# Eight fused layers on one core: boundary work moved into the statistics blocks, and VectorE normalizing two pairs ahead

**Profiler page.** The page is one execution under the profiler, slowest core; times in us unless marked ns, Lnnn a source line. Parts: engine busy times, 40 slices in busy tenths (PEclk is TensorE's granted clock), DMA queues, the critical chain, the costliest instruction groups (busy, mean ns, idle before and its releaser), DMA issues. The chain is left out here.

```text
span 1689.6 us, 32001 instructions
## 1 busy us (share of the span) xinstructions
PE 1217.6 (72%) x8040; PEld 856.1 (51%) x8041; DVE 1000.8 (59%) x2404; ACT 703.0 (42%) x1377; POOL 653.5 (39%) x832
## 2 busy tenths in 40 slices
PE   2995459998848859957599867499551489898820
PEld 1664337675525524336477555377440257676610
DVE  4894433324759953995388624488548645555444
ACT  2883123432338854755188611388410013333200
POOL 2782032213637710310177510377300016555376
PEclk9997569998869979968799956599855599889855
DMA  4332032213611110021111000334310004435443
GB/s 129 114 117 92 32 100 66 62 56 100 184 34 38 35 57 0 0 69 38 33 38 37 13 12 1 119 135 147 144 51 0 19 15 130 124 117 129 98 125 109
DMA packets 108087, 123.32 MB, mean 73 GB/s; under 512 B 19331, under 2 KB 94956, under 8 KB 106604
## 3 DMA queue, kind: packets, MB, share of 16 engines
q1 hardware_dynamic: 96588, 85.71, 16.1%
q0 software_dynamic: 11136, 30.42, 7.0%
q10 hardware_dynamic: 288, 6.29, 0.9%
HBM read 89.85 MB, written 32.51 MB: 72 GB/s over the span
## 5 line engine op out<-in xcount | busy, mean ns | idle before, releaser
L349 POOL TENSOR_TENSOR a_t<-a_t,a_mx 128x512 f32<-128x512 f32 x256 | 267.2, 1050 | 121.7 <-DVE a_mx L367 115.1
L361 DVE TENSOR_TENSOR a_t<-a_ps,a_bias 128x512 f32<-128x512 f32 x256 | 169.5, 683 | 51.2 <-PE a_ps L493 47.3
L1372 PE MATMUL f_re_ps<-f_w_in,f_re_xT 128*128 x544 | 189.3, 473 | 0.0
L509 PE MATMUL a_ps<-ident,a_p 128*128 128x128 f32 x1024 | 169.7, 289 | 22.5 <-ACT a_p L445 12.3
L437 ACT ACTIVATE a_pT<-a_ps 128x512 f32<-128x512 f32 x256 | 152.7, 597 | 47.4 <-PE a_ps L509 46.8
L445 ACT ACTIVATE a_p<-a_t 128x512 f32<-128x512 f32 x256 | 160.3, 628 | 27.2 <-POOL a_t L349 26.5
L367 DVE TENSOR_REDUCE a_mx<-a_t 128x4 f32<-128x512 f32 x256 | 170.2, 676 | 0.0
L509 PEld LDWEIGHTS a_ps<-ident,a_p 128*128 128x128 f32 x1024 | 109.6, 143 | 87.3 <-issue 73.9
L1255 POOL DMA_INDIRECT f_re_xg<-f_rows_in,f_re_index x136 | 131.4, 966 | 57.8 <-issue 57.7
L1306 DVE TENSOR_TENSOR f_re_hin<-f_re_ps,f_bias 128x256 f32<-128x256 f32 (+1 forms) x136 | 68.5, 503 | 122.8 <-PE f_re_ps L1372 117.8
L1381 PE MATMUL f_re_ps<-f_w_out,f_re_hT 128*128 x512 | 136.3, 387 | 0.0
(11 more groups left out here) (305 smaller groups left out, 2283.8 us busy)
## 6 DMA issues: line engine op xcount, KB each, us to landing
f_rows_out<-f_re_y SPq DMA_DIRECT2D x136, 128.0 KB, 1.7
f_w_out<-in_L_w SPq DMA_DIRECT2D x16, 512.0 KB, 5.5
f_w_in<-in_L_w SPq DMA_DIRECT2D x8, 1024.0 KB, 5.2
a_kM<-in_ctxT SPq DMA_DIRECT2D x256, 16.0 KB, 1.7
a_vraw<-in_ctx SPq DMA_DIRECT2D x32, 128.0 KB, 2.1
f_w_in<-in_L_w SPq DMA_DIRECT2D x8, 512.0 KB, 4.0
f_rows_in<-f_np_xn SPq DMA_DIRECT2D x16, 256.0 KB, 2.1
a_kM<-a_KT SPq DMA_DIRECT2D x256, 16.0 KB, 1.7
```

The costliest lines, as they stand in the source:

```text
L349: nc.gpsimd.tensor_tensor(tc_, tc_, mx[:, c, :].unsqueeze(2).to_broadcast([P, T4, P]), ALU.subtract)\
L361: nc.vector.tensor_tensor(t_sb[:, c, :].rearrange("p (t s) -> p t s", t=T4), ps_s[:, c, :].rearrange("p (t s) -> p t s", t=T4), b.unsqueez ...
L509: last = nc.tensor.transpose(ps_t[turned_in(u, c)][:, t * P:(t + 1) * P], p_sb[:, c, t * P:(t + 1) * P], ident[:, :])
L1372: last = nc.tensor.matmul(PS[:, 2 + u, 0:FG], xT[:, u, d, :], w_in[:, one(expert(1)), d, :].rearrange("p o n -> p (o n)"), start=(d == 0), ...
```

**Timings so far.**

| | before |
|---|---|
| median of three runs | 1696.18 us (1687.78 to 1696.44) |
| profiled execution: its own time | 1691.36 us |
| span in the profile | 1689.6 us |
| granted TensorE clock | 0.826 |
| TensorE matmul busy | 1217.6 us (72%) |
| VectorE busy | 1000.8 us (59%) |
| ScalarE busy | 703.0 us (42%) |
| GpSimd busy | 653.5 us (39%) |

**Computes.**

```python
x = x + _L0_xattn_ref(ctx_1024, ctx_1024, _layernorm(x), mask_qk, W_out, b_out)      # a0: 16 heads of 16, integer mask
x = x + _L0_ffn_ref(_layernorm(x), router_w, w1, b1, w2, b2)                         # f0: 8 experts, top 2
x = x + _L1_xattn_ref(_layernorm(x), ctx_1024, ctx_1024, mask_bool, mask_bool)       # a1: no projections
x = x + _L1_ffn_ref(_layernorm(x), w_gate, w_up, w_down)                             # f1: quantized, gated
x = x + _L2_xattn_ref(_layernorm(x), ctx_1024, ctx_1024, Wq, bq, Wo, bo)             # a2: causal
x = x + _L2_ffn_ref(_layernorm(x), base_w, base_b, lora_A, lora_B, router_w, router_b)  # f2: low rank, 8 ways
x = x + _L3_xattn_ref(_layernorm(x), ctx_1024, ctx_1024, mask_k, Wq, bq, Wk, bk, Wv, bv, Wo, bo)  # a3
x = x + _L3_ffn_ref(_layernorm(x), gw, gb, w1, b1, ..., sb2)                         # f3: 32 experts, top 4, one shared
```

```python
def _layernorm(x, axis=-1, eps=1e-05):
    m = jnp.mean(x, axis=axis, keepdims=True)
    v = jnp.var(x, axis=axis, keepdims=True)
    return (x - m) / jnp.sqrt(v + eps)
```

**Modification.**

- The semaphores of a pool are not cleared when its scope ends. They are kept until the next `norm_statistics`, where GpSimd clears them after its memsets; those after the last one are not cleared.
- In `norm_statistics` SyncE no longer waits for GpSimd's memsets ahead of the loads (f2 keeps that wait).
- The keys and values of the first two batches of each attention are issued by SyncE in the statistics block, behind the loads and the memsets.
- VectorE prepares the mask bias (`prepare`) at the end of the statistics block, behind a wait for the loads; its own block goes.
- The first bias of f0 and f3 is loaded in eight parts during `assign_slots`, no longer as one broadcast by ScalarE in the statistics block.
- In `norm_and_product` VectorE normalizes pairs 0 and 1 first, and then pair i+2 before it reads the products of pair i; before it normalized pair i+1 there.

```diff
     def sem(self, name):
-        self.sems.append(self.stack.enter_context(self.nc.semaphore(f"{self.layer}_{name}")))
+        self.sems.append(self.held.enter_context(self.nc.semaphore(f"{self.layer}_{name}")))
         return self.sems[-1]
 
-    def clear(self):
-        if self.sems:
-            with self.nc.Block() as block:
-
-                @block.gpsimd
-                def _(pool):
-                    for s in self.sems:
-                        pool.sem_clear(s)
+    def retire(self):
+        RETIRED.append(self)
...
-def norm_statistics(nc, layer, X, raw, mean, rstd, scale, loads, zeros=(), ones=(), bias_load=None, fresh=False):
+def norm_statistics(nc, layer, X, raw, mean, rstd, scale, loads, zeros=(), ones=(), fresh=False, fill_first=False, first_keys=None, last=None):
+    used = list(RETIRED)
+    RETIRED.clear()
     with ExitStack() as stack:
+        for pool_used in used:
+            stack.callback(pool_used.held.close)
...
                     nc.gpsimd.memset(z, 1.0).then_inc(filled, 1)
+                for pool_used in used:
+                    for sem in pool_used.sems:
+                        pool.sem_clear(sem)
                 if zeros or ones:
                     pool.wait_ge(filled, len(zeros) + len(ones))
 
             @block.sync
             def _(sp):
-                if zeros or ones:
+                if fill_first:
                     sp.wait_ge(filled, len(zeros) + len(ones))
                 for dst, src in loads:
                     sp.dma_start(dst, src).then_inc(loaded, 16)
+                if first_keys is not None:
+                    sp.wait_ge(filled, len(zeros) + len(ones))
+                    first_keys(sp)
                 if loads:
                     sp.wait_ge(loaded, 16 * len(loads))
...
                 c.do(nc.vector.scalar_tensor_tensor(rstd[:, :], t[3][:, :], float(scale), t[0][:, :], ALU.mult, ALU.mult))
+                if last is not None:
+                    if loads:
+                        dve.wait_ge(loaded, 16 * len(loads))
+                    last(c)
 
             @block.scalar
             def _(act):
-                if bias_load is not None:
-                    bias_sb, bias, bias_in = bias_load
-                    act.dma_start(bias_sb[:, :, :].rearrange("p e f -> p (e f)"), bias.partition_broadcast(P)).then_inc(bias_in, 16)
                 act.wait_ge(var_ready, 1)
...
+        def first_keys(sp):
+            load(sp, 0, 0)
+            load(sp, 1, 1)
+
+        norm_statistics(nc, layer, X, raw, mean, rstd, 1.0 if proj else scale, loads, zeros, ones, fresh=fresh,
+                        first_keys=first_keys, last=prepare)
...
-                load(0, 0)
-                load(1, 1)
                 load_experts(0)
...
-                def run(i, u, ahead, now):
-                    if ahead:
-                        k, w = i + 1, 1 - u
-                        if later(k, 2):
-                            dve.wait_ge(x_done, k - 1)
-                            if rows_out is not None:
-                                dve.wait_ge(out_stored[w], 8 * (k - w))
...
+                def normalize(k, w, first=False):
+                    if not first:
+                        dve.wait_ge(x_done, k - 1)
+                        if rows_out is not None:
+                            dve.wait_ge(out_stored[w], 8 * (k - w))
+                    for g in range(G):
+                        last = nc.vector.tensor_scalar(xn[:, w, g, :], row(X, G * k + g), col(mean, G * k + g), col(rstd, G * k + g),
+                                                       ALU.subtract, ALU.mult)
+                    last.then_inc(xn_ready, 1)
...
+                normalize(0, 0, first=True)
+                normalize(1, 1, first=True)
+                with dve.Fori(0, STEPS // 2 - 1) as j:
+                    for u in range(2):
+                        normalize(2 * j + 2 + u, u)
+                        read(2 * j + u, u)
+                read(STEPS - 2, 0)
+                read(STEPS - 1, 1)
...
+            @block.sync
+            def _(sp):
+                G = E // 8
+                N = bias_sb.shape[2]
+                for g in range(8):
+                    if g >= 2:
+                        sp.wait_ge(entered, 2 * g - 3)
+                    sp.dma_start(bias_sb[:, G * g:G * (g + 1), :].rearrange("p e f -> p (e f)"), bias[G * N * g:G * N * (g + 1)].partition_broadcast(P))\
+                      .then_inc(bias_in, 16)
...
-                dve.wait_ge(bias_in, 16)
+                dve.wait_ge(bias_in, 128)
```

More of the change, by code:

```diff
@@ L67, in __init__ @@
     def __init__(self, nc, stack, layer):
-        self.nc, self.stack, self.layer, self.sems = nc, stack, layer, []
-        stack.callback(self.clear)
+        self.nc, self.stack, self.layer = nc, stack, layer
+        self.held = ExitStack()
+        self.sems = []
+        stack.callback(self.retire)
     def sb(self, name, shape, dtype=F32):
@@ L74, in sem @@
     def sem(self, name):
-        self.sems.append(self.stack.enter_context(self.nc.semaphore(f"{self.layer}_{name}")))
+        self.sems.append(self.held.enter_context(self.nc.semaphore(f"{self.layer}_{name}")))
         return self.sems[-1]
-    def clear(self):
-        if self.sems:
-            with self.nc.Block() as block:
-                @block.gpsimd
-                def _(pool):
-                    for s in self.sems:
-                        pool.sem_clear(s)
+    def retire(self):
+        RETIRED.append(self)
+RETIRED = []
 def constants(nc, x_dram, X, ident, below):
@@ L223, in attention @@
                       (mask_q[:, :], mask[1])]
-        norm_statistics(nc, layer, X, raw, mean, rstd, 1.0 if proj else scale, loads, zeros, ones, fresh=fresh)
         PS = stack.enter_context(nc.psum_tensor(f"{layer}_ps", [P, 8, 512], F32))
@@ L232, in attention @@
         half_b = PS[:, 7, D:2 * D]
-        prepared = m.sem("prepared")
         ctx_in = [m.sem("ctx_in0"), m.sem("ctx_in1")]
@@ L244, in attention @@
         LAST = B - 1
[L247 to L275, removed]
         def turned_in(u, c):
@@ L298, in landed, with prepare, body, load @@
             return 16 * DMAS * ((k - w) // 2 + 1) if known(i) else 8 * DMAS * (k - w) + 16 * DMAS
+        def prepare(c):
+            c.do(nc.vector.scalar_tensor_tensor(nmr[:, :], mean[:, :], -1.0, rstd[:, :], ALU.mult, ALU.mult))
+            if mask_kind in ("int_qk", "int_k"):
+                c.do(nc.vector.tensor_scalar(bias[:, :, :], mask_in[:, :, :], 0.0, MASKED, ALU.is_equal, ALU.mult))
+            elif mask_kind == "causal":
+                c.do(nc.vector.tensor_scalar(bias[:, 0, :], below[:, :], 0.0, MASKED, ALU.is_equal, ALU.mult))
+            else:
+                c.do(nc.vector.tensor_scalar(inv[:, :], below[:, :], -999999.0, None, ALU.mult))
+                c.do(nc.vector.tensor_tensor(bias[:, :, :], mask_in[:, :, :], inv[:, :].unsqueeze(1).to_broadcast([P, B, P]), ALU.mult))
+                c.do(nc.vector.tensor_copy(qm[:, :], mask_q[:, :]))
+            if proj:
+                c.do(nc.vector.tensor_scalar(bqs[:, :], bq_sb[:, :], scale, None, ALU.mult))
+        def body(engine, run):
+            run(-2, 0)
+            run(-1, 1)
+            run(0, 0)
+            run(1, 1)
+            with engine.Fori(1, (B - 2) // 2) as j:
+                run(2 * j, 0)
+                run(2 * j + 1, 1)
+            run(LAST - 1, 0)
+            run(LAST, 1)
+            run(LAST + 1, 0)
+        def load(sp, k, w):
+            if not known(k) or k >= 2:
+                sp.wait_ge(s_done, T4 * (k - 1))
+                sp.wait_ge(v_ready, k - 1)
+            for g in range(HT):
+                sp.dma_start(kM[g * DH:(g + 1) * DH, w, :, g % 2, :], ctxT[one(k), :, :].rearrange("o (t h r) s -> h (o r) t s", t=KD, r=DH)[g])\
+                  .then_inc(ctx_in[w], 16)
+            sp.dma_start(vraw[:, w, :], ctx[one(k), :, :].rearrange("o s d -> (o s) d")).then_inc(ctx_in[w], 16)
+        def first_keys(sp):
[3 more added lines that the diff above has]
+                        first_keys=first_keys, last=prepare)
         with nc.Block() as block:
@@ L303, in _ @@
             def _(sp):
[L304 to L311, removed]
                 def load_experts(j):
@@ L318, in load_experts @@
                         sp.dma_start(w_out_sb[:, e, :, :], w_out[:, e, :, :]).then_inc(weights_in, 16)
-                load(0, 0)
-                load(1, 1)
                 load_experts(0)
                 with sp.Fori(1, B // 2) as j:
-                    load(2 * j, 0)
-                    load(2 * j + 1, 1)
+                    load(sp, 2 * j, 0)
+                    load(sp, 2 * j + 1, 1)
                     load_experts(j)
@@ L648, in _ @@
-                body(dve, run)
+                def normalize(k, w, first=False):
[7 more added lines that the diff above has]
+                    last.then_inc(xn_ready, 1)
@@ new lines, in read @@
+                def read(i, u):
```

(24 more changed lines are left out.)

**After the run.** Change in run time: -5.3%.

| | before | after |
|---|---|---|
| median | 1692.80 us (four runs, 1687.78 to 1696.44) | 1601.76 us (four runs, 1601.15 to 1604.69) |
| ratio to before | | 0.9468, 95% interval 0.9435 to 0.9501 |
| span in the profile | 1689.6 us | 1599.9 us |
| granted TensorE clock | 0.826 | 0.846 |

The kernel is faster by 91 us. The forecast was 66 (1630 us, counted from 1696.18 us), and the time lies under its range of 1608 to 1654 us.

A forecast was written before the change was run, and what follows sets the result against it. The prediction took single waits with every engine idle between layers, and TensorE waiting for VectorE in the norm stages, as the bound; clears 29, first keys 12, loads 9 and norm stages 17 sum to 67 us, giving 1630 us, range 1608 to 1654.

The forecast's parts named there:

- the size of the norm stages: In the three norm stages, TensorE waits 1.37 us per step for VectorE's next pair; over 24 steps about 17 us go.
- The clears: Between stages, 331 semaphore clears at 44 ns and 30 blocks' barriers at 0.5 us lie in the open; 29 us gained.
- The loads ahead of the norm stages: Ahead of the three norm stages VectorE waits 18.9 us; earlier loads and the bias broadcast leaving gain about 9 us more.
- The first keys: At the four attentions' starts, key issue moved beside the statistics gains 5, 4, 1, 5 us, less 3 already counted: 12.
- The clock as the way to the other side: In attention and expert stages the granted clock falls from 0.826 to 0.76, giving 1735 us; chance of slower 0.03.

**Why the change gave 91 us and not the 66 that were forecast.**

**The main cause.** The largest part of the gain is VectorE's order in the three norm stages. Before, VectorE normalized a pair of batches only after it had read the products of the pair before, and TensorE waited for it in nearly every step: 25.0 us in 19 waits inside the stages. With the new order alone, the kernel took 1652.57 instead of 1688.49 us (ratio 0.9799, interval 0.9772 to 0.9826), and the change without it was 35.0 us slower than the whole change (38 by the ratios to before). The three stages fell from 111.70 to 75.35 us. The next largest part, about 31 us, is the blocks of clears that went.

**The step that failed: the size of the norm stages.** The mechanism was right: TensorE waited for VectorE. The term for it was 17 us, and the stages gave 36.35. The prediction read a wait of 1.37 us in one step of f0, had 24 steps, and then put 17 us where its own product is 33, for "some of them at the ends". Nothing in the trace asked for half. The waits view of the whole kernel has a line for this pair of instructions (66.2 us in 22 waits, of which three, together 41.2 us, lie ahead of the stages): 25.0 us in 19 waits. The term was 8 us too small there.

It also took TensorE's own work as fixed. That work fell by 11.8 us, of which 9.6 lie in f2: 40.60 us at a granted clock of 0.66 before, 31.04 at 0.79 after, for the same 160 instructions. The stage moves between the two levels of the clock, 1.2 and 2.4 GHz: eight products with the base weights took 3.76 us before in the first three steps, and 1.97 us in each of the last six steps after. With the old order f2's clock was 0.59, 0.66 and 0.71 in three kernels, with the new order 0.79, 0.79, 0.84 and 0.87 in four, and of these 0.84 with nothing else changed. The prediction did widen its range for the clock, but for the way down too, and wrote nothing into the sum. Page "TensorE: Matmul & The Clock Gate" of the Trainium skill, section "The HAM clock gate", says that a gate passes half or all of a 2.4 GHz clock, by how busy the array has been. In f2 the trace agrees: TensorE was busy 79% of the stage before, at 0.66, and 94% after, at 0.79. In f0 it does not, and there the measurement decides: TensorE was busy 71% of 29.93 us before and 95% of 21.10 us after, and was granted 0.50 in both.

**The clears: right.** 331 clears of 44 ns and 29 of 30 barriers of 0.5 us were put at 29 us. With the clears alone moved into the statistics blocks the kernel was 30.9 us faster (ratio 0.9818, interval 0.9796 to 0.9841). In its trace the pauses between the stages were 28.2 us shorter and the attentions, which hold pauses of their own, 4.5 us.

**The loads ahead of the norm stages: right in mechanism, 4 us too small.** The prediction had 9 us beyond the clears for loads that start earlier and for the bias broadcast that leaves; the three pauses ahead of the norm stages lost 13.1. With the broadcast put back into the statistics block, the pauses ahead of f0's and f3's norm stages were 3.79 and 9.79 us instead of 0.53 and 0.55, and the kernel took 15.6 us more. The earlier start of the loads, left in, brought well under 1 us. In f3's stretch before (1212 to 1228 us) the DMA view shows what the small loads ran beside. The columns are packets, MB and the share of the 16 DMA engines' time:

```profile
q10 hardware_dynamic: 144, 4.19, 63.0%
q1 hardware_dynamic: 460, 0.08, 2.6%
```

The broadcast is 144 packets for 4.19 MB on one queue, 9 on each of 16 engines, and takes 12.3 us to land; the small loads are 460 packets for 0.08 MB on another queue, 29 on each engine. The prediction had the two share the queues; what they share is the engines. Page "DMA: Bandwidth & Descriptors" of the Trainium skill, section "Queues, rings and completion order", says that a DMA engine takes turns between queues, one packet at a time. By that rule 29 small packets would outlast 9 large ones, if the packets of the profile are what takes turns. The trace fits it: the stage starts at 1226.51, 1.4 us after the broadcast landed (1212.78 + 12.3). That the turns are the cause was argued from these counts and not tested; that the broadcast is the cause was.

**The first keys: wrong.** The prediction took 15 us from the move of the first key loads (5, 4, 1 and 5 in the four attentions), 12 of them beyond the clears. All that the attentions gained beyond the clears was 4.0 us, and the move of the keys has no part in it: with only the keys put back into the work block, the kernel took 1601.64 us against 1601.76, and its four attentions 540.26 us against 540.79. The prediction did write that the barrier waits for the issue, but counted no loss from it. The 18 issues take about 8.4 us of SyncE's sequencer (789.08 to 797.52 in the third attention). In the third attention VectorE was done with its preparation at 792.48 us and the next block began at 797.99, since the barrier waited for SyncE; the attention lost 3.2 us by the move, more than the other three gained together (2.7). What the 4.0 us consist of (mask bias without a block of its own, loads ahead of the memsets, spread between runs) was not taken apart. The spread alone may cover them: with only VectorE's order changed, the attentions, left as they were, took 546.04 us against 549.26 before.

**The clock as the way to the other side: did not come.** A lower clock in the attentions and expert stages was named as the strongest danger. The granted clock of the whole span rose from 0.826 to 0.846. TensorE's busy time fell by 17.8 us (1217.6 to 1199.9), 11.8 of them in the norm stages.

Together: the norm stages gave 19 us more than forecast, the loads 4 more, the clears up to 4 more, the keys and the rest of the attentions 8 less. The last 4 us between the two traces are spread in the other stages.

**What to carry to other kernels.**

Where an engine reads results of one step and prepares the next, look in the waits view of the whole trace for the line with that pair, subtract the waits ahead of the stages and take the rest in full: here that was 25.0 us, and 24.5 of them went. Where the engine that waits can also get a higher clock from denser work, as f2 did here, leave room for that on top. A transfer's issue is work of a sequencer; moved in front of a barrier it counted here with 0.47 us each, whether anyone waited for the data or not, so put it there only where another engine works longer in the same block. Keep a broadcast of megabytes away from small loads that a barrier waits for.

**What was not expected of the hardware.**

- A norm stage with TensorE busy for 95% of 21 us stayed at a granted clock of 0.50, while another with larger products, 94% busy (31.04 of 33.04 us), had 0.79. Between these two the busy share alone didn't settle the clock.
- A stage behind small loads of 0.08 MB started only when a broadcast of 4.19 MB, which another engine had issued on another queue, had landed: a pause of 9.79 us with the broadcast, 0.55 without.
- 48.1 us of pauses between the stages were 2.8% of the span, and 26.8 of them went with the blocks of clears, with no change to any stage's work.
